# Batch attention: TensorE takes the last two batches of a sum, with a reordered ScalarE and a longer TensorE loop

## The edit

VectorE's sum covers 14 of the 16 batches and goes to `partial` in SBUF. TensorE adds the two others and `partial` in a PSUM bank that was unused (`join`: three f32 matmuls with the identity), between the two shifts of a pair, for the pair two back; ScalarE's Ln reads that bank. ScalarE inverts after the first exponential of a pair instead of the second, and copies the heads' bank ahead of unit 6 instead of behind unit 7. The loops begin after three steps instead of seven and end one step before the last instead of three; TensorE's turns 30 steps at a time, the others' three.

```diff
--- before.py
+++ after.py
@@ -1365,17 +1365,21 @@
 
     BUFS = 4
     LAG = 3
+    LONG = 30
     with ExitStack() as ctx:
         m = Memory(nc, ctx, prefix)
         score = [m.ps(f"score{i}", (P, BATCH * HALF)) for i in range(3)]
         heads_bank = m.ps("heads")
+        total_bank = m.ps("total")
+        COUPLES = BATCH // 2 - 1
 
 
         keys = m.sb("keys", [P, PIECES, BATCH * P], BF16)
         queries = m.sb("queries", [P, 3, BATCH * P], BF16)
         e = [m.sb(f"e{i}", [P, BATCH // 2, P, 2], F32) for i in range(BUFS)]
         top = [m.sb(f"top{i}", [P, HALF], F32R) for i in range(2)]
-        total = [m.sb(f"total{i}", [P, P], F32) for i in range(2)]
+        partial = [m.sb(f"partial{i}", [P, P], F32) for i in range(2)]
+        total = total_bank[:, 0:P]
         log = m.sb("log", [P, P], F32)
         inverse = [m.sb(f"inverse{i}", [P, P], F32) for i in range(2)]
 
@@ -1383,9 +1387,9 @@
         heads_out = m.sb("heads_out", [P, 3, TILE], F32)
         minus = m.sb("minus", [P, P], F32R)
         (keys_padded, queries_padded, zeroed, minus_set, queries_loaded, stored, scored, top_done,
-         shifted, e_done, summed, log_done, inverse_done, normed, v_copied, weighted,
+         shifted, e_done, summed, joined, log_done, inverse_done, normed, v_copied, weighted,
          copied) = m.sems("keys_padded queries_padded zeroed minus_set queries_loaded stored "
-                          "scored top_done shifted e_done summed log_done inverse_done normed "
+                          "scored top_done shifted e_done summed joined log_done inverse_done normed "
                           "v_copied weighted copied")
         keys_loaded = [m.sem(f"keys_loaded{i}") for i in range(PIECES)]
         v = k.xT[:, :].rearrange("p (b c n) -> p b c n", b=BATCH, c=PIECES)
@@ -1461,15 +1465,14 @@
             store(STEPS - 1, HEADS - 1, PIECES - 1)
             sync.wait_ge(stored, 16 * 4 * STEPS)
 
-        def over_steps(eng, body):
-
-            for s in range(7):
-                body(s, s % 3)
-            with eng.Fori(2, STEPS // 3 - 1) as i:
-                for r in range(1, 4):
-                    body(i * 3 + r, r % 3)
-            for s in range(STEPS - 3, STEPS):
-                body(s, s % 3)
+        def over_steps(eng, body, turn=3):
+
+            for s in range(3):
+                body(s, s)
+            with eng.Fori(0, (STEPS - 4) // turn) as i:
+                for r in range(turn):
+                    body(i * turn + r + 3, r % 3)
+            body(STEPS - 1, 0)
 
         def begins(s):
             return isinstance(s, int) and s == 0
@@ -1514,6 +1517,16 @@
                         skip_group_check=True)
                 part.then_inc(weighted, 1)
 
+            def join(pair, slot):
+
+                pe.wait_ge(summed, pair + 1)
+                wait(pe, log_done, pair)
+                for n, part_of in enumerate((e[slot][:, COUPLES, :, 0], e[slot][:, COUPLES, :, 1],
+                                             partial[slot % 2][:, :])):
+                    part = nc.tensor.matmul(total, k.ident[:, :], part_of,
+                                            start=(n == 0), stop=(n == 2), skip_group_check=True)
+                part.then_inc(joined, 1)
+
             def score_unit(s, r, u):
                 if u % 2 == 0:
                     pe.wait_ge(queries_loaded, (s + 1) * (16 * TERMS))
@@ -1522,8 +1535,10 @@
 
             def step(s, r):
                 for c in range(PIECES):
-                    for u in (2 * c, 2 * c + 1):
-                        shift(s * UNITS + u, (2 * r + u) % 3, u % 2)
+                    shift(s * UNITS + 2 * c, (2 * r + 2 * c) % 3, 0)
+                    if not begins(s) or c >= 2:
+                        join(s * PIECES + c - 2, (c - 2) % PIECES)
+                    shift(s * UNITS + 2 * c + 1, (2 * r + 2 * c + 1) % 3, 1)
                     for u in (2 * c + 2, 2 * c + 3):
                         if u < UNITS:
                             score_unit(s, r, u)
@@ -1540,7 +1555,9 @@
             pe.wait_ge(queries_padded, 1)
             for u in range(2):
                 score_unit(0, 0, u)
-            over_steps(pe, step)
+            over_steps(pe, step, LONG)
+            for c in range(PIECES - 2, PIECES):
+                join((STEPS - 1) * PIECES + c, c)
             for c in range(PIECES - LAG, PIECES):
                 values_of((STEPS - 1) * PIECES + c, c, STEPS - 1, HEADS - 1)
 
@@ -1555,9 +1572,10 @@
 
             def add_up(pair, slot):
                 dve.wait_ge(e_done, (pair + 1) * 2)
-                wait(dve, log_done, pair - 1)
-                nc.vector.tensor_reduce(total[slot % 2][:, :],
-                                        e[slot][:, :, :, :].rearrange("p a q t -> p q a t"),
+                wait(dve, joined, pair - 1)
+                nc.vector.tensor_reduce(partial[slot % 2][:, :],
+                                        e[slot][:, 0:COUPLES, :, :].rearrange(
+                                            "p a q t -> p q a t"),
                                         AX.XY, ALU.add).then_inc(summed, 1)
 
             def step(s, r):
@@ -1585,9 +1603,9 @@
 
             def invert(pair, slot):
 
-                act.wait_ge(summed, pair + 1)
+                act.wait_ge(joined, pair + 1)
                 wait(act, inverse_done, pair)
-                nc.scalar.activation(log[:, :], total[slot % 2][:, :], ACT.Ln).then_inc(log_done, 1)
+                nc.scalar.activation(log[:, :], total, ACT.Ln).then_inc(log_done, 1)
                 act.wait_ge(log_done, pair + 1)
                 wait(act, normed, pair - 1)
                 nc.scalar.activation(inverse[slot % 2][:, :], log[:, :], ACT.Exp,
@@ -1596,20 +1614,21 @@
             def step(s, r):
                 for u in range(UNITS):
                     c, half, slot = u // 2, u % 2, (2 * r + u) % 3
+                    if u == UNITS - 2 and not begins(s):
+                        copy_heads(s - 1, (r - 1) % 3)
                     act.wait_ge(shifted, s * UNITS + u + 1)
                     wait(act, weighted, s * PIECES + c - BUFS + 1)
                     nc.scalar.activation(
                         e[c][:, :, half * HALF:(half + 1) * HALF, :],
                         score[slot][:, :].rearrange("p (a t q) -> p a q t", a=BATCH // 2, t=2),
                         ACT.Exp).then_inc(e_done, 1)
-                    if half and (c or not begins(s)):
-                        invert(s * PIECES + c - 1, (c - 1) % PIECES)
-                    if u == UNITS - 1 and not begins(s):
-                        copy_heads(s - 1, (r - 1) % 3)
+                    if not half and (c >= 2 or not begins(s)):
+                        invert(s * PIECES + c - 2, (c - 2) % PIECES)
 
             nc.scalar.preload_act_table_set("natural_log_exp_and_others")
             over_steps(act, step)
-            invert(STEPS * PIECES - 1, PIECES - 1)
+            for c in range(PIECES - 2, PIECES):
+                invert((STEPS - 1) * PIECES + c, c)
             copy_heads(STEPS - 1, 0)
 
         @block.gpsimd
```

## What the kernel has to compute

```python
Q = (x @ Wq.T + bq).reshape(B, S, H, dk)      # B 16, S 512, H 16, dk 8
K = (x @ Wk.T + bk).reshape(B, S, H, dk)
V = (x @ Wv.T + bv).reshape(B, S, H, dk)
scores = jnp.einsum('bqhd,bkhd->hbqk', Q, K)
attn = jax.nn.softmax(scores, axis=1)
heads = jnp.einsum('hbqk,bkhd->bqhd', attn, V).reshape(B, S, dm)
return heads @ Wo.T + bo
```

## Baseline

| what | value |
|---|---|
| time, median of 3 | 3037.14 us (3034.35 to 3043.13) |
| profiled execution: time, span | 3035.41 us, 3033.6 us |
| busy share of the span: TensorE, VectorE, ScalarE, GpSimd | 86%, 83%, 62%, 71% |
| window 1400 to 1600 us, inside the batch attention: busy TensorE, VectorE, ScalarE, GpSimd | 155.29, 198.75, 121.09, 185.21 us of 200 |
| granted TensorE clock in that window | 0.98 |
| GpSimd's copy of values (line 1625), one | 0.29 us |

### Its profile

The page is one execution under the profiler, slowest core; times in us unless marked ns, Lnnn a source line. Parts: engine busy times, 40 slices in busy tenths (PEclk is TensorE's granted clock), DMA queues, the critical chain, the costliest instruction groups (busy, mean ns, idle before and its releaser), DMA issues. The chain is left out here.

```text
span 3033.6 us, 77639 instructions
## 1 busy us (share of the span) xinstructions
PE 2615.8 (86%) x25776; PEld 2018.7 (67%) x25776; DVE 2512.4 (83%) x4163; ACT 1878.2 (62%) x3279; POOL 2168.0 (71%) x1452
## 2 busy tenths in 40 slices
PE   5999999985777777777777777599999999999998
PEld 4777777764555555555555555477777777777776
DVE  5777777777999999999999999477777777777776
ACT  4666666665566656656666656466666666666665
POOL 2666666666899999999999999566666666741156
PEclk9999999998999999999999999799999999999999
DMA  3000000026111111111111111100000000000001
GB/s 117 8 8 7 7 7 7 7 49 134 44 34 35 32 31 33 33 31 31 32 35 31 31 32 29 37 15 12 9 14 14 14 0 1 0 1 0 0 18 39
DMA packets 91207, 77.27 MB, mean 25 GB/s; under 512 B 63456, under 2 KB 72032, under 8 KB 90720
## 3 DMA queue, kind: packets, MB, share of 16 engines
q1 hardware_dynamic: 89552, 75.55, 9.2%
q10 hardware_dynamic: 1552, 0.42, 0.1%
HBM read 50.76 MB, written 25.17 MB: 25 GB/s over the span
## 5 line engine op out<-in xcount | busy, mean ns | idle before, releaser
L1628 POOL TENSOR_TENSOR heads_e<-heads_e,heads_inverse 128x2048 f32<-128x2048 f32 x256 | 1048.6, 4103 | 94.4 <-ACT heads_inverse L1593 90.7
L1601 ACT ACTIVATE heads_e<-heads_score 128x1024 f32<-128x1024 f32 x512 | 511.1, 1024 | 384.0 <-PE heads_score L1498 370.5
L1552 DVE TENSOR_REDUCE heads_top<-heads_score 128x64 fp32r<-128x1024 f32 x512 | 600.2, 1213 | 9.8 <-PE heads_score L1488 9.8
L1559 DVE TENSOR_REDUCE heads_total<-heads_e 128x128 f32<-128x2048 f32 x256 | 582.3, 2275 | 0.0
L776 POOL TENSOR_TENSOR late_h_low<-late_h,late_h_high 128x512 fp32r<-128x512 f32 x256 | 330.2, 1292 | 210.5 <-ACT late_h_high L677 210.5
L776 POOL TENSOR_TENSOR early_h_low<-early_h,early_h_high 128x512 fp32r<-128x512 f32 x256 | 331.0, 1293 | 208.9 <-ACT early_h_high L677 208.7
L1498 PE MATMUL heads_score<-heads_top,heads_minus 128*128 128x512 f32 x1024 | 362.2, 447 | 133.2 <-DVE heads_top L1552 127.3
L1511 PE MATMUL heads_heads<-heads_e,heads_values 128*32 128x128 f32 x8192 | 292.1, 282 | 114.5 <-ACT heads_heads_out L1583 112.4
L1498 PEld LDWEIGHTS heads_score<-heads_top,heads_minus 128*128 128x128 f32 x1024 | 160.0, 190 | 283.8 <-DVE heads_top L1552 265.2
L1488 PEld LDWEIGHTS heads_score<-heads_queries,heads_keys 128*128 128x128 bf16 x8192 | 264.9, 99 | 114.0 <-issue 76.0
L1488 PE MATMUL heads_score<-heads_queries,heads_keys 128*128 128x64 bf16 x8192 | 303.1, 195 | 33.9 <-DMA heads_queries<-thirds_q 19.5
(11 more groups left out here) (277 smaller groups left out, 6041.7 us busy)
## 6 DMA issues: line engine op xcount, KB each, us to landing
heads_keys<-thirds_k SPq DMA_DIRECT2D x512, 32.0 KB
heads_queries<-thirds_q SPq DMA_DIRECT2D x512, 32.0 KB
thirds_q<-early_heads_thirdsq SPq DMA_DIRECT2D x48, 128.0 KB, 2.3
thirds_k<-early_heads_thirdsk SPq DMA_DIRECT2D x48, 128.0 KB, 2.3
xT<-in_xT SPq DMA_DIRECT2D x16, 256.0 KB, 2.7
x_kept<-xT SPq DMA_DIRECT2D x16, 256.0 KB, 2.0
heads_kept<-heads_heads_out SPq DMA_DIRECT2D x256, 16.0 KB
late_heads_in<-heads_kept SPq DMA_DIRECT2D x16, 256.0 KB, 2.8
```

The source lines that it names most:

```text
L1552: nc.vector.tensor_reduce(top[half][:, :], score[slot][:, :].rearrange("p (b q) -> p q b", b=BATCH), AX.X, ALU.max).then_inc(top_done, 1)
L1559: nc.vector.tensor_reduce(total[slot % 2][:, :], e[slot][:, :, :, :].rearrange("p a q t -> p q a t"), AX.XY, ALU.add).then_inc(summed, 1)
L1601: nc.scalar.activation(e[c][:, :, half * HALF:(half + 1) * HALF, :], score[slot][:, :].rearrange("p (a t q) -> p a q t", a=BATCH // 2, t=2 ...
L1628: nc.gpsimd.tensor_tensor(e[piece][:, :, :, :], e[piece][:, :, :, :], inverse[piece % 2][:, :].unsqueeze(1).unsqueeze(3).broadcast_to([P, ...
```

## A guess before measuring

The prediction took VectorE to bound the batch attention: at most 256 x 0.27 = 68 us, with GpSimd's waits a net 0.24 us x 256 = 61 us off, giving 2976 us, range 2964 to 3004.

## Timing with the edit

The kernel now needs 2.3% less time.

The kernel after takes 2969.29 us (2967.30 to 2972.75) beside 3036.93 us for the kernel before in the same rounds: ratio 0.9771, 95% interval 0.9758 to 0.9784, so 67.6 us or 2.3% off. The profiled execution spans 2970.6 us.

The account below looks back on a forecast made before the run.

Parts of the forecast that it names:

- VectorE's sum is 0.27 us shorter in each of 256 pairs: Batch attention on VectorE: sum cut from 2048 to 1792 elements, 0.27 us less a pair, 68 us at most.
- TensorE's join fits: Between TensorE's two shifts: three added f32 matmuls cost 0.7 to 0.9 us, covered narrowly by 0.98 us idle a pair.
- the strongest case on the other side: On TensorE: join delays second shift and scores, eating 0.5 us a pair against 0.27 gained; near 3,095 us; slower 0.04.
- The long loop "should be worth little": TensorE's longer loop: claimed to be worth little, with no figure given.
- The early copy of the heads' bank: On ScalarE: head copy moves ahead of unit 6, where it no longer holds TensorE; no size given.
- GpSimd makes some pairs wait, pitch 4.2 to 4.22: GpSimd's multiplication with copies of values: floor about 4.2 us, level with VectorE's new 4.19, so some pairs wait.
- The later inverse: On ScalarE: inverse comes some 2.5 us later; four buffers of e give 16.8 us against a latency of about 16.

## Review

### Why the prediction was right, and where it was not

**The main cause: VectorE's sum is 0.27 us shorter in each of 256 pairs.** I had said that VectorE bounds the batch attention, that cutting its sum from 2048 to 1792 elements saves 0.27 us a pair, and that 68 us is the most that can come of it. The kernel went from 3036.93 to 2969.29 us, 67.6 off. VectorE waits under 10 us in the stage before and after, and sum follows sum by 4.46 us before and 4.19 after. With the sum put back to sixteen batches and all else of the change kept, the kernel took 3038.74 us beside 3040.54; with the sum cut and nothing else changed (two batches left out of the total) it took 2963.23. So the shorter sum gives all of the gain, and the other parts only keep TensorE from eating it (the inverse's new place was never put back alone). That the 67.6 us come so close to the 68 is in part chance: beside the pitch, 6 us came off with nine long pairs at a lower TensorE clock that only the kernel before has, and some 8 us went back where the long loop turns, once, and at the ends of the stage.

**TensorE's join fits: right, by two errors that cancel.** I had put three f32 matmuls at 0.7 to 0.9 us, into an idle time of 0.98 us a pair. But that idle time belongs to the old pitch; at 0.27 us less a pair only 0.71 us of it is there. In the trace after, the join takes 0.60 us from its start to the second shift's, and part of that lies under the end of the first shift. The second shift starts 1.17 us after the first (1.14 before), as VectorE's second maximum ends, with no wait recorded; 0.30 us a pair stays idle. So the strongest case on the other side, a second shift delayed by 0.5 us, did not come.

**The long loop "should be worth little": wrong, and it could have cost the forecast.** With TensorE's loop turning three steps instead of thirty (a step is four pairs), and all else as after, the kernel took 3042.44 us beside 3040.54 for the kernel before: the loop's length holds the whole gain, about 73 us (1.0011 less 0.9771, of 3040). At each of 19 branches back TensorE stood 3.35 us without anything to wait for, and VectorE waited 75.0 us instead of 8.7. The prediction gave no reason for putting the loop at nothing. The trace before shows no gap at its turns, but that was true of the old body only. With the join the body of three steps grows from 1632 to 1776 matmuls, loads counted, and the instruction queue from 0.90 MB to 3.51. Three idle matmuls a pair, put into the kernel before with the short sum, brought the same gaps (17 of 3.0 us) and 3.44 MB, and took it from 2963.23 to 3087.76 us. The branch back takes 0.21 us with the smaller body, during whose turns nothing is fetched, and 3.3 to 4.3 us with the larger one. The forecast stood because the change happened to hold the long loop; as far as the prediction goes, that is luck. The Trainium skill says in "Runtime: NRT & Kernel Launch", section "Instruction fetch mechanics", that a taken branch to a target that the engine no longer holds makes it fetch before it can go on; the gaps and the traffic here agree. It gives TensorE room for 2048 instructions. By that figure alone both bodies would stay, as a turn is 1705 instructions before and 1849 with the idle matmuls, everything counted; the larger did not stay, and the measurement decides. It also speaks of a window of only two blocks of 256 instructions; a body of 1632 matmuls and loads that turns without traffic or gap does not agree with that, and the measurement decides.

**The early copy of the heads' bank: right, with no size given.** ScalarE's copy was put ahead of a step's seventh exponential, so that TensorE need not wait for it. Put back behind the eighth, with all else as after, it makes TensorE wait 1.0 us a step and the kernel takes 2984.25 us, 14 us more by the ratios. It is needed only since the join took the idle time: with the short sum alone and the late copy, VectorE waits 5.7 us in the whole stage.

**GpSimd makes some pairs wait, pitch 4.2 to 4.22: wrong, by a term that was too large.** I took three multiplications in a row, 12.38 us, as its floor, 4.13 each and 4.2 with the copies of values. But that row holds a wait too short to break it in the profile. Its second and third multiplication, and the inverse that the third needs, in the kernel before:

```profile
1502.60 4.11 POOL L1628 TENSOR_TENSOR heads_e<-heads_e,heads_inverse 128x2048 f32<-128x2048 f32 x1
1506.44 0.31 ACT L1593 ACTIVATE heads_inverse<-heads_log 128x128 f32<-128x128 f32 x1
1506.82 4.09 POOL L1628 TENSOR_TENSOR heads_e<-heads_e,heads_inverse 128x2048 f32<-128x2048 f32 x1
```

The second started 1502.60 - 1498.54 = 4.06 us after the first, the third 4.22 us after the second, just behind its inverse. With VectorE's sum cut to twelve batches (two more left out of the total) GpSimd ran at 4.12 us a pair, copies included, without a break. So there was room, and the pitch after is VectorE's 4.19. That is most of why the time came out 7 us below the 2976 that I gave: 0.01 to 0.03 us a pair are 3 to 8 us. GpSimd is the next bound: that run, with another 256 elements less on VectorE, took 2954.02 us, 17 us less where another 68 would have come from VectorE alone.

**The later inverse: right that it does not stall, but it has a price.** Four buffers of the exponentials did hold, and VectorE waits 0.3 us for ScalarE in the whole stage. The end of the stage, from VectorE's last sum to the next stage's first load, grew from 15.3 to about 18.7 us.

### What to carry to other kernels

Moving work from the bounding engine paid its full time here until the next engine was full; read that engine's floor from a stretch where nothing paces it, not from rows that touch each other. Before adding instructions to a loop's body, look at whether that body is now fetched at each turn: the instruction queue's bytes and gaps without a releaser at the turns tell. If it is, fewer and longer turns give the time back. The gap reaches the time where it is longer than what the engine has in hand: 3.35 us here, against 0.30 us of idle time a pair, on an engine that does not even bound the stage.

### What was not expected of the hardware

A loop of 1632 matmuls and weight loads (1705 instructions in all) turned on TensorE without instruction traffic (none in 17 turns, 0.90 MB in the whole program), without a gap, and with a branch of 0.21 us; one of 1776 (1849 to 1861 in all) is fetched at each turn, the branch takes 3.3 to 4.3 us, and the gap costs 3.0 to 3.35 us of TensorE's time. Where between the two the edge lies was not tried. Over the whole program after the change 3.00 MB in 183 packets are 16.4 KB each, which agrees with the blocks of 16 KiB that the same section of the Trainium skill's "Runtime: NRT & Kernel Launch" gives. The fetch itself did not slow straight code: with the thirty-step loop, which brings the program's instruction traffic to 3.00 MB, the pitch between the turns was 4.19 us, the same as in the trace of the kernel before with the short sum alone, which fetched nothing while its loop turned.

The gaps also brought TensorE's clock down: at the end of all 17 gaps of the kernel with the idle matmuls, and of 16 of 19 with the short turns, its granted clock went to 0.50 of full speed for 3.4 to 6.8 us. What that adds to a gap's price was not separated.
